# A width of 288 columns for an expert's last tile, and a plan in units of 32 rows

**Profile.** One profiled execution on the slowest core, in us unless ns is written; L12 is line 12 of the kernel. 1 busy time (PEld: TensorE's weight loads), 2 busy tenths in 40 slices (PEclk: granted clock), 3 DMA queues, 4 the chain that ended last, 5 costly groups with the idle time before them and its releaser, 6 DMA issues.

```text
span 801.2 us, 19173 instructions
## 1 busy us (share of the span) xinstructions
PE 670.7 (84%) x5772; PEld 611.5 (76%) x5773; DVE 548.6 (68%) x1884; ACT 418.4 (52%) x1056; POOL 422.9 (53%) x452
## 2 busy tenths in 40 slices
PE   2439999999998890651699999999999999999994
PEld 1438888888887760541599999989989899999993
DVE  8827667878678879535675776767777776675553
ACT  2625665676766540331555465555655655555552
POOL 2077777777667748777214433444344434444334
PEclk9558999999999975565699999999999999999997
DMA  9991554355311312469524241333423433113111
GB/s 291 283 249 43 146 149 111 79 144 152 129 39 42 134 58 87 146 217 305 170 87 125 82 165 58 113 125 102 143 62 112 144 104 119 61 60 93 54 60 49
DMA packets 90102, 97.93 MB, mean 122 GB/s; under 512 B 10027, under 2 KB 79029, under 8 KB 89900
## 3 DMA queue, kind: packets, MB, share of 16 engines
q1 hardware_dynamic: 71548, 62.39, 26.0%
q0 software_dynamic: 18480, 34.66, 14.2%
HBM read 81.85 MB, written 31.13 MB: 141 GB/s over the span
## 4 chain that ended last, share of the span: by engine, by line
PE 74%; DVE 9%; ACT 6%; issue 4%; DMA 3%; POOL 2%; SPq 1%; POOLq 0%; DVEq 0%; ACTq 0%
PE psE L1509 16%; PE psY L1300 8%; PE psE L1511 8%; PE psH L1498 8%; PE psH L1499 8%; PE psH L1500 8%; PE psQ L1289 4%; PE psQ L1310 3%; PE codes L1263 2%; PE psT L1272 2%; PE psH L1482 2%; PE psL L1340 2%; ACT xT L1590 1%; DVE stats L676 1%; POOL expert_in L545 1%
## 5 line engine op out<-in xcount | busy, mean ns | idle before, releaser
L517 POOL DMA_INDIRECT nbr<-xn_rows,idx x160 | 164.2, 1026 | 90.8 <-issue 81.4
L1509 PE MATMUL psE<-w_parts,h_hi 128*128 128x512 f32 x552 | 202.6, 401 | 0.0
L1754 ACT ACTIVATE z_all<-psH,b1T 128x384 f32<-128x384 f32 x192 | 112.4, 585 | 162.8 <-PE psH L1500 162.8
L1203 DVE TENSOR_TENSOR h_lo<-z_all,h_hi 128x384 fp32r<-128x384 f32 x192 | 106.6, 558 | 95.6 <-ACT h_hi L1755 90.9
L1511 PE MATMUL psE<-w_parts,h_lo 128*128 128x256 f32 x552 | 154.7, 280 | 0.0
L601 POOL DMA_INDIRECT out<-y_out,tok_now x72 | 74.2, 1030 | 109.1 <-DVE y_out L1179 92.9
L1498 PE MATMUL psH<-x_hi,w_hi 128*128 128x384 f32 (+2 forms) x384 | 124.9, 325 | 4.1 <-DVE x_lo L1158 2.3
L1499 PE MATMUL psH<-x_lo,w_hi 128*128 128x384 f32 (+2 forms) x384 | 125.3, 326 | 0.0
L1500 PE MATMUL psH<-x_hi,w_lo 128*128 128x384 f32 (+2 forms) x384 | 124.8, 325 | 0.0
L1509 PEld LDWEIGHTS psE<-w_parts,h_hi 128*128 128x128 f32 x552 | 103.7, 188 | 19.2
L1755 ACT ACTIVATE h_hi<-psH,b1T 128x384 fp32r<-128x384 f32 x192 | 111.2, 579 | 0.0
(11 more groups left out here) (353 smaller groups left out, 1156.6 us busy)
## 6 DMA issues: line engine op xcount, KB each, us to landing
w_raw<-in_L_ffn_W SPq DMA_DIRECT2D x16, 1024.0 KB, 5.8
x_in<-expert_in SPq DMA_DIRECT2D x25, 390.0 KB, 4.0
adj_even<-in_adj SPq DMA_DIRECT2D x4, 2048.0 KB
late<-in_adj SPq DMA_DIRECT2D x4, 2048.0 KB
expert_in<-pad_row SPq DMA_DIRECT2D x8, 520.0 KB, 6.4
x_all<-in_x SPq DMA_DIRECT2D x4, 1024.0 KB, 8.9
xn_rows<-z_all SPq DMA_DIRECT2D x4, 1024.0 KB
out<-x_all SPq DMA_DIRECT2D x4, 1024.0 KB, 6.8
```

Source lines behind the costliest of these rows:

```text
L517: pool.indirect_dma_start(nbr[:, u * K + k, :], None, xn_rows, bass.IndirectOffsetOnAxis(ap=idx[:, u, k:k + 1], axis=0), bounds_check=ROW0 ...
L1203: dve.tensor_tensor(h_lo[:, hc, :], h_f[:, hc, :], h_hi[:, hc, :].bitcast(F32), ALU.subtract).then_inc(hl_ready, 1)
L1509: pe.matmul(psE[:, q, :], h_hi[:, hc, m], w2_parts[:, b, hc].rearrange("p s c -> p (s c)"), start=(hc == 0), stop=False)
L1754: act.activation(h_f[:, hc, :], psH[:, hc % RING, 0:T], ACT.Relu, bias=b1T[:, e * HC + hc:e * HC + hc + 1])
```

**Old kernel.**

| what | value |
|---|---|
| median of three runs | 804.13 us |
| profiled execution, own time | 802.89 us |
| its span in the profile | 801.2 us |
| TensorE matmul, busy | 670.7 us (84%) |
| TensorE weight load, busy | 611.5 us (76%) |
| VectorE, busy | 548.6 us (68%) |
| GpSimd, busy | 422.9 us (53%) |
| ScalarE, busy | 418.4 us (52%) |
| share of TensorE in the chain that ended last | 74% |
| first tile's first layer begins, last tile's first layer ends | 389.4 us, about 785 us |

**Reference program.**

```python
x = x + gnn(layernorm(x), adj, Wq, Wk, Wv)          # x: 4096 x 256
h = layernorm(x)
probs = softmax(h @ W_router)                       # 8 experts
topk_p, topk_i = top_k(probs, 2)
topk_p = topk_p / topk_p.sum(-1)
combine = (one_hot(topk_i, 8) * topk_p[..., None]).sum(1)
for e in range(8):
    y = relu(h @ W1[e] + b1[e]) @ W2[e] + b2[e]     # 256 -> 1024 -> 256
    out = out + combine[:, e:e+1] * y
x = x + out
```

**Change tried.** The list of widths for a last tile gets a third entry: two parts and 256 columns, three parts and 288 columns (new), three parts and 320. The plan counts rows in units of 32, of which a full tile has 12, and forms the index of the tail from two comparisons and the test for none, one VectorE operation more than before. The number of full tiles is now rounded so that a tail of 11 units, as before one of 321 rows and more, runs as a full tile. On TensorE each expert has a third conditional body with a tile's instructions.

```diff
@@ -63,11 +63,11 @@
 XS = RING - CC
 MAX_COUNT = -(-N // T)
 MAX_TILES = (2 * N + E * (T - 1)) // T
-UNIT = 64
+UNIT = 32
 PER = T // UNIT
-PER_B = 10
+PER_B = 12
 PER_M = -(-(1 << PER_B) // PER)
-TAILS = ((2, 4 * UNIT), (3, 5 * UNIT))
+TAILS = ((2, 8 * UNIT), (3, 9 * UNIT), (3, 10 * UNIT))
 REGION = N + T + P
 PAD = T + P
 HIDE = 1e6
@@ -1122,7 +1122,7 @@
             link(dve.tensor_scalar(plan_i[:, 1], plan_i[:, 0], UNIT.bit_length() - 1, None, ALU.logical_shift_right))
             link(dve.tensor_scalar(plan_f[:, 1], plan_i[:, 1], float(PER), None, ALU.max))
             link(dve.tensor_scalar(plan_i[:, 0], plan_f[:, 1], float(PER - 1), float(PER_M), ALU.add, ALU.mult))
-            dve.tensor_scalar(plan_i[:, 1], plan_f[:, 1], float(PER_M), None, ALU.mult)
+            dve.tensor_scalar(plan_i[:, 1], plan_f[:, 1], 1.0, float(PER_M), ALU.add, ALU.mult)
             link(dve.tensor_scalar(plan_i[:, 0], plan_i[:, 0], PER_B, None, ALU.logical_shift_right))
             link(dve.tensor_scalar(plan_i[:, 1], plan_i[:, 1], PER_B, None, ALU.logical_shift_right))
             link(dve.tensor_copy(plan_f[:, 2], plan_i[:, 0]))
@@ -1132,7 +1132,8 @@
             link(dve.tensor_copy(plan[:, 1], plan_f[0:1, 0]))
             link(dve.tensor_copy(plan[:, 3], plan_f[0:1, 3, E - 1:E].to_broadcast([1, E])))
             link(dve.scalar_tensor_tensor(plan_f[:, 4], plan_i[:, 1], -float(PER), plan_f[:, 1], ALU.mult, ALU.add))
-            link(dve.tensor_scalar(plan_f[:, 5], plan_f[:, 4], TAILS[0][1] / UNIT + 0.5, None, ALU.is_gt))
+            link(dve.tensor_scalar(plan_f[:, 5], plan_f[:, 4], TAILS[1][1] / UNIT + 0.5, None, ALU.is_gt))
+            link(dve.scalar_tensor_tensor(plan_f[:, 5], plan_f[:, 4], TAILS[0][1] / UNIT + 0.5, plan_f[:, 5], ALU.is_gt, ALU.add))
             link(dve.scalar_tensor_tensor(plan_f[:, 6], plan_f[:, 4], 0.5, plan_f[:, 5], ALU.is_gt, ALU.add))
             link(dve.scalar_tensor_tensor(plan_f[:, 7], plan_i[:, 1], 4.0, plan_f[:, 6], ALU.mult, ALU.add))
             link(dve.scalar_tensor_tensor(plan_f[:, 8], plan_f[:, 0], float(1 << PACK_B), plan_f[:, 7], ALU.mult, ALU.add))
```

**Estimate beforehand.** The prediction took TensorE as the limit where the change acts: 1.9 to 2.6 us gained on three to four tiles, less 0.3 to 0.5 us added, net about 1.8 us, giving 802.3 us, range 800.3 to 805.2.

**Effect.** The kernel now needs 5.3% more time.

| | before | after |
|---|---|---|
| median | 803.35 us (4 runs, 802.14 to 805.00) | 846.62 us (4 runs, 843.74 to 848.94) |
| span of the profiled execution | 801.2 us | 847.2 us |

The ratio is 1.0531, with a 95% interval of 1.0499 to 1.0564: the kernel is slower by 43 us. The changed file is one line longer, so L1499 to L1501, L1510 and L1512 are L1498 to L1500, L1509 and L1511 of before. The medians of before that stand beside the experiments (803.65 and 802.84 us) are of the same kernel, run again next to them.

The account below looks back on a forecast made before the run.

Parts of the forecast that it names:

- TensorE is the limit where the change acts: First-layer matmuls: no 320-wide one waited, only 4.1 us idle before 256 of 384 columns, so columns saved come off the time.
- The gain, three to four tiles at 0.64 us each: Last tiles of 257 to 288 rows: 32 fewer columns save 13 ns in each of 48 first-layer matmuls; 1.9 to 2.6 us.
- The cost, one small VectorE operation and one more branch for each expert: Added work in the plan on VectorE and per expert on TensorE, together estimated at 0.3 to 0.5 us.
- The rival named in the prediction: TensorE's sequencer stops at all eight experts, 0.6 us each, 4.8 us less 1.9 gained: 807.0 us; slower-end chance 0.11.

**Why the prediction was wrong.**

The prediction said 802.3 us (800.3 to 805.2) and gave an end slower by over 0.3% a chance of 0.11. Measured were 846.62 against 803.35 us. The main cause is that TensorE's loop over the experts became too long to be held: its code was fetched again on every trip, and TensorE stopped for it, 34.1 us in six stops where there were 1.8 us before.

**TensorE is the limit where the change acts: right.** It is also why every stop of its sequencer went straight into the time.

**The gain, three to four tiles at 0.64 us each, 1.9 to 2.6 us: about right in sum, partly by luck.** Four of the five tiles of 320 columns became 288. From the start of such a tile to the next tile's it takes 15.39 us where it took 16.21 (the tail of expert 6: 769.19 to 784.58 after, 722.42 to 738.63 before), a gain of 0.8 us and not 0.64. But the last tile of all, counted in, gave nothing: from its start to the end of the span it is 27.7 us before (773.50 to 801.2) and 27.75 after (819.45 to 847.2). In the changed kernel's chain of waits the end hangs there not on TensorE but on the scatter of the tile before it and the gather of the last tile's rows:

```profile
820.28 0.15 PE psH L1501
...
826.86 0.53 POOL out L601
...
834.77 2.49 DMA acc<-out,tok_next
...
838.29 0.48 DVE y_out L1180
...
841.92 0.97 POOL out L601
```

Before, this chain ran through the last tile's second layer on TensorE, so with less work there the end passed to the next chain, no earlier:

```profile
789.06 0.14 PE psE L1511
789.22 0.73 DVE y_part L1214 x2
```

So three tiles count, 2.4 us: each gave more than was counted, and the last one less.

**The cost, one small VectorE operation and one more branch for each expert, 0.3 to 0.5 us: this is the step that failed.** A branch was priced, and the code behind it was not. The new entry in the list of widths is a whole tile written out, 102 matmuls, and it stands twice in TensorE's loop over pairs of experts: 580 matmuls before, 784 after. That is the main cause of the 43 us. The instruction queue q8 fetched 6 packets in the expert stage before, for four trips, and 38 after. Four more kernels carry it. With the widths left as they were and only an expert's first full tile written out, so that the loop has 784 matmuls and no longer skip, 36 packets were fetched and the kernel took 822.7 us (one run). With 288 in the list in place of 320 (580 matmuls) it was 6 packets and 807.7 us. And with the third body kept for the even experts, 840.5 us and 34 packets with two bodies for the odd ones (682 matmuls), 811.1 us (one run) and 6 packets with one (596). What the last lies above the kernel before is chiefly something else: 3.2 us by a tail of 256 columns that it runs with 320, 2.7 by one stop on the first trip, 2.1 by a later start, of 8.1 us between the profiled executions.

On this the Trainium skill (Runtime: NRT & Kernel Launch, section Instruction fetch mechanics) says that instructions are fetched in blocks of 16 KiB, and that a taken branch whose target is outside the current window of two pages has to wait for a DMA fetch of the target's page. The trace agrees on the blocks, 38 packets for 0.62 MB, and on the waits, 2.5 to 10.6 us at branches with a fetch beside each. It doesn't agree on a window of two: the loop of before took 6 packets on its first trip and ran three more trips without another, with stops of at most 0.8 us.

**The rival named in the prediction, that longer code stops the sequencer at every expert: right in kind, wrong in size and in chance.** It was priced at 0.6 us a stop, from the three issue waits of before, eight of them, and 807.0 us. Those were waits in a loop that was held, and no measure of one that isn't. In one that isn't, the stops were of two kinds. A return to the head of the loop cost 8.0, 10.6 and 5.0 us in the changed kernel (the second with a skip over two bodies just ahead of it); with the loop over experts written out and all else kept, the stops at these three places came to 1.8, 3.8 and none, and the time to 829.5 us. A skip over two bodies into code not yet there cost 2.5 to 4.6 us; the same skip in a loop that is held and has run before cost 0.8.

**What the prediction didn't count at all: the clock.** After the stops of 4.1, 5.0, 8.0 and 10.6 us the granted clock was 0.50 to 0.52, which is 1.2 GHz, for about 5.7 us, and then 0.97 to 1.00; after the one of 3.8 us it was 0.73 over such a stretch, and after the one of 2.5 us it stayed at 1.00. The pair of full tiles behind the stop of 8.0 us took 37.6 us for 34.9. Over the stage this is an estimated 13 us of the 46 between the profiled executions, 12.1 of them measured on the pairs of experts 2 to 6, beside 32 us of stops.

Not settled: where between 596 and 682 matmuls the limit lies; what sets the length of one stop (0.7 to 10.6 us) beyond the number of blocks fetched in it (3 in that of 8.0 us, 4 in that of 10.6, one to three in the others or in the microsecond ahead of them); and the 2.8 us by which the first layer began later. In the runs of this study it began between 387.1 and 392.2 us, late (391.5) in a kernel that held its loop too, so it doesn't follow the fetches.

**What to carry to other kernels.**

A conditional variant of a large body is paid for in code, taken or not. Before adding one inside a loop, count the instructions of the loop on the engine that sets the time, and look at the packets of the instruction queue in that stretch: if they are those of one trip (6 packets for four trips here), the loop is held, and the question is whether it still will be. A variant that replaces another leaves the loop as long as it was (6 packets with 288 in place of 320), but it can still cost: that kernel took 807.7 us, as one tail ran as a full tile and one skip of the first trip stopped TensorE for 3.0 us. A gain of 0.8 us a tile can't pay for one stop. Where the engine is stopped for some microseconds, look for a lower clock behind it; and a gain in the very last tile counts only if the chain at the end still runs through it when it is shorter, which it didn't here.

**What the runs showed of the hardware.**

- The step is sharp: 6 packets for loops of 580 and 596 matmuls, 34, 36 and 38 for 682, 784 and 784. A loop just too long isn't fetched only for what no longer fits: 8.5 to 9.5 packets a trip on the mean, where the loop of 580 took 6 once, and in the changed kernel 9, 13 and 9 on the later trips, where the first took 7.
- Straight code that was never run before stopped TensorE at no place inside a tile: written out for eight experts, the stage fetched 30 packets, and its six issue waits, 18.3 us in all, stood only behind skips, ahead of an expert's tiles or of a tail.
- In a loop that is held and has run before, the stops that are left are 0.5 to 0.8 us long and stand behind skipped bodies, with no packet of q8 near them.
- Two loops of equal length, both fetched anew, lost 19 and 43 us: the one with long skips lost more than twice as much as the one without (which had one run).
